# Start of a cross-attention kernel: products on ones ahead of the loads, loads issued in turn, first keys by pieces, first low splits on VectorE

### What does this kernel compute?

```python
# hidden_states (32, 56, 512), vision_features (32, 1500, 512), mask (32, 1500)
Q = (hidden_states @ Wq.T + bq).reshape(B, L, NH, HD)
K = (vision_features @ Wk.T + bk).reshape(B, Vn, NH, HD)
Vv = (vision_features @ Wv.T + bv).reshape(B, Vn, NH, HD)
scores = jnp.einsum('blhd,bvhd->bhlv', Q, K) / np.sqrt(HD)
scores = jnp.where(mask, scores, -jnp.inf)
attn = jax.nn.softmax(scores, axis=-1)
ctx = jnp.einsum('bhlv,bvhd->blhd', attn, Vv).reshape(B, L, H)
x = hidden_states + ctx @ Wo.T + bo
mu = jnp.mean(x, axis=-1, keepdims=True)
var = jnp.mean(jnp.square(x - mu), axis=-1, keepdims=True)
return (x - mu) / jnp.sqrt(var + 1e-05) * ln_g + ln_b
```

### What does the change do?

- `WARM` = 3 products on a block of ones (448 columns, float32) are the first work of TensorE; VectorE fills the block first. Their output goes to a bank that the queries overwrite later.
- SyncE waits for an earlier load to land before it issues the next ones, and the first half of the value weights is issued before the fourth piece.
- The first keys are made piece by piece (250 columns) instead of in pairs; the first value part comes after the third piece, the second after the fourth.
- All six low splits of the first batch row are on VectorE; two were on GpSimd.
- The order of ScalarE's and VectorE's work follows this; the mask is kept in another part of `v_sb`, so that the second value eviction has no wait for the mask's copies.

```diff
--- before.py
+++ after.py
@@ -38,6 +38,7 @@
 NPR = 6
 KR = 96
 EPS = 1e-5
+WARM = 3
 
 MASKED = -3.0e38
 FLOOR = -1.0e38
@@ -115,10 +116,11 @@
         at += KT * D
         wv_raw = stage[:, at:at + KT * D].rearrange("p (h k n) -> p h k n", h=2, k=KT)
         v_flat = v_sb[:, :, :].rearrange("p c n -> p (c n)")
-        mask_bias = v_flat[0:B, 3 * D:3 * D + S]
+        mask_bias = v_sb[0:B, 0:6, DH:DH + S // 6]
         mask_i = mask_bias.bitcast(I32)
         c_stage = v_flat[:, 6 * D:6 * D + NR * KT * SP_].rearrange("p (r k n) -> p r k n", r=NR, k=KT)
         q_raw = att
+        warm = p_sum[:, 0].rearrange("p j n -> p (j n)")
         q_flat = q_nat[:, :, :, :, :].rearrange("p s g b l -> p (s g b l)").bitcast(F32)
         y = q_flat[:, 0:NT * D].rearrange("p (i n) -> p i n", i=NT)
         g_out = q_flat[:, NT * D:(NT + 1) * D]
@@ -151,6 +153,7 @@
         out_stored = sem("out_stored")
 
         consts_set = sem("consts_set")
+        warm_set = sem("warm_set")
         rows_set = sem("rows_set")
         ident_ready = sem("ident_ready")
         wk_hi_ready = sem("wk_hi_ready")
@@ -204,8 +207,10 @@
 
         LAST = T - 1
 
-
-        LO_V = (0, 1, 3, 5)
+        def low_split(b, i):
+            if b == 0:
+                return c_lo_ready_v, i + 1
+            return c_lo_ready, (b - 1) * NP + i + 1
 
 
         def piece(b, i):
@@ -215,13 +220,6 @@
             if b == 0:
                 return (stage_loaded[i - NR], 16) if i >= NR else (raw_loaded[i], 16)
             return raw_loaded[i % NR], (2 * b + i // NR) * 16
-
-        def low_split(b, i):
-            if b == 0:
-                if i in LO_V:
-                    return c_lo_ready_v, LO_V.index(i) + 1
-                return c_lo_ready, (2, 4).index(i) + 1
-            return c_lo_ready, 2 + (b - 1) * NP + i + 1
 
 
         def parts(t):
@@ -277,21 +275,30 @@
             load_piece(0, 1)
             sp.wait_ge(wk_loaded[0], 16)
             load_piece(0, 2)
+            sp.wait_ge(*piece_loaded(0, 0))
+            sp.dma_start(wv_raw[:, 0], wvT[:, 0]).then_inc(wv_loaded[0], 16)
+            sp.wait_ge(*piece_loaded(0, 1))
+            sp.dma_start(const_sb[:, :], constants).then_inc(consts_loaded, 16)
             load_piece(0, 3)
-            sp.dma_start(const_sb[:, :], constants).then_inc(consts_loaded, 16)
-            sp.dma_start(wv_raw[:, 0], wvT[:, 0]).then_inc(wv_loaded[0], 16)
+            sp.wait_ge(*piece_loaded(0, 2))
             load_piece(0, 4)
+            sp.wait_ge(wv_loaded[0], 16)
             load_piece(0, 5)
-            sp.dma_start(mask_i, maskT).then_inc(mask_loaded, 16)
+            sp.dma_start(mask_i, maskT.rearrange("b (c n) -> b c n", c=6)).then_inc(mask_loaded, 16)
+            sp.wait_ge(*piece_loaded(0, 3))
             sp.dma_start(x_raw, xT).then_inc(x_loaded, 16)
+            sp.wait_ge(*piece_loaded(0, 4))
             sp.dma_start(wq_raw, wqT.rearrange("p (k n) -> p k n", k=KT)).then_inc(wq_loaded, 16)
+            sp.wait_ge(*piece_loaded(0, 5))
             sp.dma_start(wk_raw[:, 1:NG], wkT[:, 1:NG]).then_inc(wk_loaded[1], 16)
             sp.dma_start(wv_raw[:, 1], wvT[:, 1]).then_inc(wv_loaded[1], 16)
             sp.wait_ge(mask_ready, 1)
             sp.wait_ge(rows_set, 1)
-            sp.dma_start(kk[100:100 + B, 0].bitcast(F32), mask_bias).then_inc(mask_loaded, 16)
+            sp.dma_start(kk[100:100 + B, 0].bitcast(F32).rearrange("b (c n) -> b c n", c=6),
+                         mask_bias).then_inc(mask_loaded, 16)
             for j in range(NJ):
-                sp.dma_start(kk[KR:KR + 1, j].bitcast(F32), mask_bias[0:1]).then_inc(mask_row_loaded[j], 16)
+                sp.dma_start(kk[KR:KR + 1, j].bitcast(F32).rearrange("b (c n) -> b c n", c=6),
+                             mask_bias[0:1]).then_inc(mask_row_loaded[j], 16)
             sp.wait_ge(mask_loaded, 32)
             for j in range(NJ):
                 load_keys(0, j)
@@ -482,29 +489,37 @@
                 if g == NG - 1:
                     mm.then_inc(out_done, 1)
 
-            def project_first_k(q):
-
-                for i in (2 * q, 2 * q + 1):
-                    pe.wait_ge(c_hi_ready, i + 1)
+
+            pe.wait_ge(warm_set, 1)
+            for _ in range(WARM):
+                nc.tensor.matmul(ps_rows[0:PW, 0, 0:HW], warm[:, 0:PW], warm, start=True, stop=True)
+
+            def project_first_k(i):
+
+                q, half = divmod(i, 2)
+                pe.wait_ge(c_hi_ready, i + 1)
                 pe.wait_ge(wk_lo_ready, 1)
-                if bank_taken(0, "k", q):
+                if half == 0 and bank_taken(0, "k", q):
                     pe.wait_ge(*bank_taken(0, "k", q))
-                bank = part_bank(0, "k", q)[:, 0:SQ]
-                keys = slice(q * SQ, (q + 1) * SQ)
+                bank = part_bank(0, "k", q)[:, half * SP_:(half + 1) * SP_]
+                keys = slice(i * SP_, (i + 1) * SP_)
                 for k in range(KT):
                     nc.tensor.matmul(bank, wk_hi[:, 0, k], c_hi[:, k, keys], start=(k == 0), stop=False)
                     nc.tensor.matmul(bank, wk_lo[:, 0, k], c_hi[:, k, keys], start=False, stop=False)
-                for i in (2 * q, 2 * q + 1):
-                    pe.wait_ge(*low_split(0, i))
+                pe.wait_ge(*low_split(0, i))
                 for k in range(KT):
                     mm = nc.tensor.matmul(bank, wk_hi[:, 0, k], c_lo[:, k, keys], start=False, stop=(k == KT - 1))
-                mm.then_inc(kproj_done, 1)
+                if half:
+                    mm.then_inc(kproj_done, 1)
 
             project_first_k(0)
             project_first_k(1)
+            project_first_k(2)
             project_v(0, 0, 8)
-            project_first_k(2)
+            project_first_k(3)
             project_v(0, 8, 16)
+            project_first_k(4)
+            project_first_k(5)
             project_q()
             project_v(0, 16, 24)
 
@@ -690,14 +705,13 @@
                 act.wait_ge(vproj_done, t * NV + n + 1)
                 if t >= NG and g % 2 == 0 and n == 0:
                     act.wait_ge(pv_done, t - 2)
-                if t == 0 and n == 1:
-
+                if t == 1 and n == 0:
+
+                    act.wait_ge(c_lo_ready_v, NP)
+                if t == 2 and n == 0:
                     act.wait_ge(mask_loaded, 32)
                     for j in range(NJ):
                         act.wait_ge(mask_row_loaded[j], 16)
-                if t == 1 and n == 0:
-                    act.wait_ge(c_lo_ready, 2)
-                    act.wait_ge(c_lo_ready_v, len(LO_V))
                 c = (g % 2) * 2 * NV + 2 * n
                 half = slice((g // 2) * DH, (g // 2 + 1) * DH)
                 nc.scalar.copy(v_sb[0:SC, c:c + 2, half], part_bank(t, "v", n)[0:SC, :].rearrange(
@@ -733,17 +747,17 @@
             split_hi(0, 0)
             split_hi(0, 1)
             split_hi(0, 2)
-            split_hi(0, 3)
+            split_wv_hi(0)
             act.wait_ge(consts_loaded, 16)
             evict_k_hi(0, 0)
-            split_wv_hi(0)
+            split_hi(0, 3)
             split_hi(0, 4)
-            evict_k_hi(0, 1)
             split_hi(0, 5)
             evict_v(0, 0)
+            evict_k_hi(0, 1)
+            evict_v(0, 1)
+            split_wk_hi(1)
             evict_k_hi(0, 2)
-            split_wk_hi(1)
-            evict_v(0, 1)
             for g in range(NG):
                 act.wait_ge(q_raw_ready, g + 1)
                 nc.scalar.copy(q_nat[:, 0, g], q_raw[:, g].rearrange("p (b l) -> p b l", b=B)).then_inc(q_hi_ready, 1)
@@ -907,20 +921,23 @@
                 nc.vector.tensor_tensor(wk_lo[:, groups], wk_raw[:, groups], wk_hi[:, groups].bitcast(F32),
                                         ALU.subtract).then_inc(wk_lo_ready, 1)
 
+            nc.vector.memset(warm, 1.0).then_inc(warm_set, 1)
             nc.vector.memset(ones[:, :], 1.0)
             nc.vector.memset(eps[:, :], EPS)
             nc.vector.memset(m3[:, :, :].bitcast(F32), 1.0).then_inc(consts_set, 1)
             split_wk_lo(0)
             split_lo(0)
             split_lo(1)
-            split_lo(3)
-            dve.wait_ge(consts_loaded, 16)
-            evict_k_lo(0, 0)
+            split_lo(2)
             dve.wait_ge(wv_hi_ready, 1)
             nc.vector.tensor_tensor(wv_lo[:, 0], wv_raw[:, 0], wv_hi[:, 0].bitcast(F32),
                                     ALU.subtract).then_inc(wv_lo_ready, 1)
+            dve.wait_ge(consts_loaded, 16)
+            evict_k_lo(0, 0)
+            split_lo(3)
+            split_lo(4)
+            split_lo(5)
             evict_k_lo(0, 1)
-            split_lo(5)
             dve.wait_ge(mask_loaded, 16)
             nc.vector.tensor_scalar(mask_bias, mask_i, 0, MASKED, ALU.is_equal, ALU.mult).then_inc(mask_ready, 1)
             nc.vector.tensor_copy(ident_r[:, :], ident[:, 0:PW]).then_inc(ident_ready, 1)
@@ -1039,8 +1056,6 @@
             nc.gpsimd.memset(qt[KR:KR + 3, :, :, :, :].bitcast(F32), 1.0)
```

(2 more changed lines are left out.)

### What does the profiler show before the change?

The page is one execution under the profiler, slowest core; times in us unless marked ns, Lnnn a source line. Parts: engine busy times, 40 slices in busy tenths (PEclk is TensorE's granted clock), DMA queues, the critical chain, the costliest instruction groups (busy, mean ns, idle before and its releaser), DMA issues.

```text
span 497.4 us, 10536 instructions; the slowest of 8 cores (489.4 to 497.4 us)
## 1 busy us (share of the span) xinstructions
PE 470.6 (95%) x4468; PEld 417.5 (84%) x4468; DVE 368.8 (74%) x405; ACT 204.4 (41%) x396; POOL 78.1 (16%) x54
## 2 busy tenths in 40 slices
PE   1999999999999999999899999999899999999992
PEld 1798889898898989898798989989698998988770
DVE  2554877797778777797677778787766978788675
ACT  3554434454443333455333443355333333443340
POOL 4303000145000000053100000044200000100412
PEclk9999999999999999999999999999899999999996
DMA  7975624548066523549057441749138470717201
GB/s 235 307 162 157 140 48 86 119 127 196 1 142 171 127 61 71 129 116 199 15 112 203 85 103 32 168 101 192 38 70 196 110 165 2 163 24 156 53 1 37
DMA packets 20478, 57.44 MB, mean 115 GB/s; under 512 B 9352, under 2 KB 9480, under 8 KB 20176
## 3 DMA queue, kind: packets, MB, share of 16 engines
q1 hardware_dynamic: 20432, 56.78, 48.9%
HBM read 18.28 MB, written 0.46 MB: 38 GB/s over the span
## 4 chain that ended last, share of the span: by engine, by line
PE 84%; DMA 7%; DVE 5%; issue 1%; SPq 1%; ACT 1%; ACTq 0%; DVEq 0%
PE ps_keys L420 15%; PE ps_rows L400 8%; PE ps_o L437 8%; PE ps_v L380 6%; PE ps_v L381 5%; PE ps_v L382 5%; PE ps_k L356 5%; PE ps_k L358 5%; PE ps_k L357 5%; DMA kk_sb<-k_hi_sb 4%; PE ps_k L380 3%; PE ps_k L381 3%; PE ps_k L382 3%; PE ps_v L356 2%; DVE m_raw_sb L866 2%; PE ps_v L358 2%
## 5 line engine op out<-in xcount | busy, mean ns | idle before, releaser
L866 DVE TENSOR_REDUCE m_raw_sb<-ps_rows 112x1 f32<-112x1500 f32 x64 | 110.1, 1720 | 85.4 <-PE ps_rows L400 85.4
L878 DVE TENSOR_REDUCE p_sum_sb<-p_ring_sb 125x112 f32<-125x1344 f32 x61 | 156.0, 2557 | 0.0
L719 ACT ACTIVATE p_ring_sb<-ps_keys 125x448 f32<-125x448 f32 x192 | 97.6, 545 | 78.2 <-PE ps_keys L420 78.1
L420 PEld LDWEIGHTS ps_keys<-qt_sb,kk_sb 99*125 99x125 f32 x768 | 98.7, 188 | 14.2 <-ACT p_ring_sb L719 7.9
L420 PE MATMUL ps_keys<-qt_sb,kk_sb 99*125 99x112 f32 x768 | 101.0, 267 | 4.7 <-ACT p_ring_sb L719 4.7
L380 PE MATMUL ps_v<-wv_hi_sb,c_hi_sb 128*125 128x256 f32 x248 | 73.4, 296 | 0.0
L381 PE MATMUL ps_v<-wv_lo_sb,c_hi_sb 128*125 128x256 f32 x248 | 69.8, 282 | 0.0
L382 PE MATMUL ps_v<-wv_hi_sb,c_lo_sb 128*125 128x256 f32 x248 | 69.7, 281 | 0.0
L1034 POOL TENSOR_TENSOR qt_sb<-q_sb,const_sb 96x448 fp32r<-96x448 f32 x16 | 14.9, 931 | 295.8 <-PE ps_keys L420 279.4
L709 ACT CAST qt_sb<-ps_rows 3x112 fp32r<-3x112 f32 x64 | 15.3, 240 | 98.5 <-PE ps_rows L406 98.4
L400 PE MATMUL ps_rows<-kk_sb,qt_sb 97*112 97x500 f32 x192 | 55.6, 397 | 0.0
(11 more groups left out here) (104 smaller groups left out, 632.0 us busy)
## 6 DMA issues: line engine op xcount, KB each, us to landing
kk_sb<-k_hi_sb SPq DMA_DIRECT2D x128, 187.5 KB, 3.4
kk_sb<-k_lo_sb SPq DMA_DIRECT2D x64, 187.5 KB, 3.3
raw_sb<-ctxT SPq DMA_DIRECT2D x21, 500.0 KB, 6.4
v_sb_sb<-ctxT SPq DMA_DIRECT2D x3, 500.0 KB, 10.7
p_ring_sb<-wvT SPq DMA_DIRECT2D x2, 512.0 KB, 13.2
p_ring_sb<-wqT SPq DMA_DIRECT2D x1, 1024.0 KB, 14.9
wo_out_sb<-woT SPq DMA_DIRECT2D x1, 1024.0 KB, 6.2
q_sb<-q_nat_sb SPq DMA_DIRECT2D x36, 28.0 KB, 2.1
```

The lines of the kernel that those rows point to most:

```text
L420: mm = nc.tensor.matmul(ps_keys[n % 2][0:SC, c * PW:(c + 1) * PW], kk[0:KR + 3, j, at:at + SC], q, start=True, stop=True)
L719: nc.scalar.activation(p_ring[0:SC, u % NPR, i * SH:(i + 1) * SH], ps_keys[n % 2][0:SC, 0:SH * PW].rearrange("p (c n) -> p c n", c=SH), AC ...
L866: nc.vector.tensor_reduce(m, ps_rows[0:PW, :, 0:SQ], AX.XY, ALU.max).then_inc(raw_max_ready, 1)
L878: nc.vector.tensor_reduce(p_sum[0:SC, t % 2, j], p_ring[0:SC, u % NPR].rearrange("p c n -> p n c"), AX.X, ALU.add).then_inc(sum_ready, 1)
```

### How long did it take before?

| | |
|---|---|
| time, median of 3 | 496.16 us |
| profiled execution: its time | 499.21 us |
| its span, slowest core (7) | 497.4 us |
| spans of the 8 cores | 489.4 to 497.4 us |
| granted TensorE clock, mean by core | 0.987 to 0.994 |
| TensorE busy | 470.6 us, 95% |
| VectorE busy | 368.8 us, 74% |
| ScalarE busy | 204.4 us, 41% |
| GpSimd busy | 78.1 us, 16% |

### Did it help?

Slower: a run takes 1.6% more time than it did.

The changed kernel takes 504.18 us (median of 4 runs, 502.15 to 505.35) against 496.27 us for the kernel before, timed beside it. The ratio is 1.0155 with a 95% interval of 1.0119 to 1.0192: slower by 1.2 to 1.9%, some 7.7 us. The forecast was 493.4 us.

What follows compares the result with a forecast made beforehand. The prediction took the chain of waits to stay mostly on TensorE; its query product would start 3.1 us earlier, of which it counted 2.8 us for late pieces, giving 493.4 us, range 491.0 to 495.8 us.

Steps and rivals of the forecast that it cites:

- Worth what it takes off the start of the run on TensorE: TensorE's gapless run up to the first query product: the change gains what it starts earlier, less what it adds inside.
- The start of the first value product, 14.2 us: Opening: bytes needed in at some 11 us, then two ScalarE copies and the value weights' split, about a microsecond each.
- The start of the query product, 24.3 us, a gain of 3.1 us: End of TensorE's opening run: the old 8.69 us plus 1.4 us for half a key product, so 3.1 us earlier.
- Query weights in by about 21 us: Loads ahead of the query product: queries and their weights, 5.3 MB in all, arrive near 21 us at 300 GB/s.
- The rival named in the forecast: Loads in turn stay at 177 GB/s, query weights land at 30 us, time about 498.8 us; slower had chance 0.07.
- Low splits on VectorE alone at 1.17 us each: VectorE in the opening: low splits without GpSimd beside them cost 1.17 us each, so VectorE keeps up.
- The ones are worth nothing: Three products in TensorE's idle first 10 us: given no gain, as the first key pieces then wait for ScalarE and VectorE.

### Why was the prediction wrong?

The forecast was 493.4 us, with 491.0 to 495.8 us as its range; measured were 504.18 us, 1.55% slower than before (interval 1.19 to 1.92%).

The main cause: the change completes the last key part of the first stage later, and a long way hangs on it that had almost no slack. Twelve copies bring the keys of a stage to `kk`. In the changed kernel they take 13 to 14 us from the first issue to the last landing, and the next stage's first key eviction waits for all of them. The change moves the last two key pieces behind the second value part, and ScalarE's eviction of them behind the rounding of weights that now land at 30 us instead of 25 us on the slowest core. The copies start at 32.95 us there instead of 26.9 us on the slowest core before. TensorE stands for 3.3 to 3.8 us on every core, and on seven of eight its clock then falls to half. With the last two key pieces multiplied and evicted ahead of the second value part again, the eviction ahead of the weights' rounding and the loads not in turn, all the rest of the change kept, the kernel took 497.51 us, 1.0019 of the kernel before (0.9987 to 1.0052), with no pause and no fall. With the same two other edits but the key pieces still behind the value part it took 500.66 us, 1.0098 (1.0069 to 1.0126).

Step by step:

- **"Worth what it takes off the start of the run on TensorE": this step failed.** The forecast followed TensorE alone and took the rest of the kernel as bound to shift with it. It never asked when the last key part would be complete, though the change puts two of its pieces behind the second value part. The copies behind it had almost no slack to give: in the kernel before they start 9.8 to 12.0 us ahead of the first scores, and two cores already stand for them, 0.2 and 1.2 us; after the change they start 7.3 to 8.6 us ahead, and all eight stand. The start of the second stage moved back by 6.0 us in the mean of the cores, where the forecast had it some 3 us earlier.
- **The start of the first value product, 14.2 us: too early.** It came at 14.4 to 17.4 us, 16.2 us in the mean. On the slowest core the value weights landed at 13.4 us, not 11, the first key pieces ran at half clock from 8.9 to 14.4 us, and the product then waited for the eviction of the first key part from its bank, which the forecast did not count.
- **The start of the query product, 24.3 us, a gain of 3.1 us: mis-sized.** The mean over the cores is 26.4 us against 27.0 us before, a gain of 0.6 us; on the slowest core it is 27.15 us. The error is that of the start: from the first value product it took 10.0 to 10.9 us, where the forecast had 10.1 us. None of the gain reached the first scores, which start at 38.7 us in the mean (38.6 us before): VectorE stood for the late last key part and took up the queries late, so from the query product to the scores it was 11.6 to 13.6 us instead of 11.6 us.
- **Query weights in by about 21 us: late, but harmless.** Issued at 18.59 us, they took 7.5 us and were in at 26.1 us on the slowest core, a microsecond ahead of their use. The rival named in the forecast, slow loads that hold the query product to 30 us, did not come about. The load that hurt was another, the later key weights. Loads in turn did lower the rate (217 GB/s against 270 GB/s in the first 25 us of the slowest cores), yet with the waits between loads taken out the kernel still took 501.2 us, 1.0112 (1.0044 to 1.0181), an interval that overlaps the changed kernel's.
- **Low splits on VectorE alone at 1.17 us each: right,** 1.20 to 1.22 us. They stay in the kernel that is level with the one before, so they are not the loss.
- **The ones are worth nothing: no gain shows, and a cost of about 2 us is not excluded.** They end at 5.3 us on the slowest core. TensorE then stands for 3.61 us, and the first key products run at half clock anyhow, 0.21 us apart; on five of the eight cores they start at full clock. Without the ones the kernel took 502.24 us, 1.0109 (1.0071 to 1.0147); this overlaps the interval of the changed kernel. The ones are still in the kernel that took 497.51 us.

A second guess fell as well. ScalarE's order was taken to be the whole cause: put back in the changed kernel it gave 3 us and not 7 (501.55 us, 1.0086), and put into the kernel before it cost nothing (497.13 us, 1.0008, interval 0.9983 to 1.0033). The second of these is a weak test, as the first copy of the keys was waiting for SyncE anyway and came only 0.4 us later. The late product costs 1% by itself; the late eviction adds to it.

What stays open: what decides whether the clock falls after a pause, why the twelve copies take up to 15.7 us in some of the altered kernels, and a rest of the loss. Of the 7.1 us by which the cores are late at the last row maximum, 1.1 us come after the first stage. The profiled execution of the changed kernel has a second fall of the clock between 340 and 380 us on five cores, the one of the kernel before on one. On core 2 the stretch from the 41st to the 49th row maximum takes 60.9 us there, where cores without a fall take some 56 to 58 us. What sets it off was not tried.

### What carries over to other kernels?

Before work is moved up in a tuned opening, list for each product not only when TensorE can start it but who takes its result, and how long the way is until somebody waits for that: here twelve copies and 13 us or more. Products with a long tail go first, products that only fill TensorE go last. An in-order engine that waits for a load holds everything behind it, so what feeds the long tail is put ahead of such a wait. And a pause of TensorE is dearer than it looks: here 2.5 us of standing cost one core 3.2 us more through the clock, and another nothing.

### What did the runs show of the hardware that was not expected?

The same pause does not always cost the same. In one run of the kernel with ScalarE's order put back, core 0 stood 2.54 us and fell to a granted clock of 0.50, core 7 stood 2.53 us and kept 1.00. In the changed kernel, one core of eight kept its full clock after 3.25 us, the other seven lost it after 3.3 to 3.8 us. The lengths overlap widely: one core kept it after 3.47 us (order put back), another lost it after 1.99 us (order put back and loads not in turn). Pauses up to 1.4 us at this place never cost clock. The Trainium skill, TensorE: Matmul & The Clock Gate, section What's actually happening, says that "the default state is throttled, and activity releases the throttle", and names two states, 1.2 and 2.4 GHz. The traces agree on the two levels: products of 500 columns came 0.23 us apart at full clock and 0.42 us apart after the fall.

Products on ones raise the clock for the work behind them on some cores and not on others. Without them the first key products came 0.21 to 0.22 us apart, half clock, on all eight cores. Over the changed kernel and four altered ones that keep the ones, 40 cores, they started at full clock on 24. Behind gaps of 2.7 to 4.3 us between the ones and the work (11 cores) they always started at half clock, behind gaps of 0.45 to 2.5 us on 5 of 29 cores, one of them after only 0.81 us. So a short gap does not decide by itself. On core 5 of the changed kernel they were followed after 1.13 us, and the first key products came 0.12 us apart; on core 2 after 3.61 us, and they came 0.21 us apart (timeline of TensorE, core 2, then core 5):

```profile
1.40 3.89 PE L495 MATMUL ps_rows<-p_sum_sb 128*112 128x448 f32 x6 [1.40 <-DVE p_sum_sb L924]
8.90 0.58 PE L507 MATMUL ps_k<-c_hi_sb,wk_hi_sb 128*128 128x250 f32 x1 [3.61 <-ACT c_hi_sb L692]
...
1.40 4.82 PE L495 MATMUL ps_rows<-p_sum_sb 128*112 128x448 f32 x6 [1.40 <-DVE p_sum_sb L924]
7.35 0.38 PE L507 MATMUL ps_k<-c_hi_sb,wk_hi_sb 128*128 128x250 f32 x1 [1.13 <-ACT c_hi_sb L692]
```

The clock column must be read with the products beside it. On the slowest core of the kernel before it shows 1.00 from 8 to 12 us, while the first key products of 500 columns there came 0.42 us apart, the spacing of half clock.
